# Sixteen-head windowed attention: probabilities turned by the DMA engines instead of TensorE, and the joints between stages reordered

## The diff under test

- The normalized probabilities (128x640, bf16) are turned by a transposing DMA from SBUF to SBUF, issued by SyncE after the normalization; the five TensorE transposes and the ScalarE copy of each item are gone. The product with V comes four items after the scores, where it came two after. There are four buffers on either side where there were two.
- Loads of the residual rows and two of the four stores of the transformed rows go from SyncE's queue to ScalarE's.
- The residual (x times one factor plus one addend) was computed by GpSimd; now VectorE's output additions take the factor in the first addition and the addend in the last.
- In the first stage the loads come in another order, and the first transforms stand partly in the middle of a projection.
- Between the gate and the down projections the last group's products change places, its product with u and its transform are taken in halves as they come ready, and the pair steps are ordered two at a time and start earlier.

```diff
-        ebuf = [tmp[:, 0:640], tmp[:, 640:1280]]
-        atbuf = [tmp[:, 1280:1920], tmp[:, 1920:2560]]
+        ebuf = [tmp[:, k * 640:(k + 1) * 640] for k in range(4)]
+        atbuf = [xtra[:, k * 640:(k + 1) * 640] for k in range(3)] + [mx[:, 3200:3840]]
...
+        FT = [{}, {}]
+        for th, counts in ((0, {4: (0, 2), 5: (0, 2), 6: (0, 2), 7: (2, 2), 8: (2, 2), 9: (0, 2)}),
+                           (1, {19: (2, 2), 20: (2, 2), 21: (2, 2), 22: (2, 2)})):
+            f = 0
+            for u, two in counts.items():
+                for part in range(2):
+                    FT[part][u] = [(th, f + k) for k in range(two[part])]
+                    f += two[part]
...
+        def in_twos(quads):
+
+            todo = []
+            for k in quads:
+                j = JORDER[k]
+                todo += [(p, k) for p in ([(j, 16 + j)] if k < 8 else []) + late[k] + ([] if k < 8 else [(j, 16 + j)])]
+                todo += [(p, k) for p in [(32 + j, 48 + j), (j, 32 + j), (16 + j, 48 + j)]]
...
+                yield two, plan_pairs(two), [q for q in quads if all(q != x for y, x in todo)]
...
             load_x(0)
             sy.dma_start(out=identb_s, in_=identb_d).then_inc(d_ident, 16)
             load_x(1)
+            load_x(2)
+            load_x(3)
+            for dst, src in ((vecs_s, vecs_d), (identf_s, identf_d), (ones_s, ones_d), (h128_s, h128_d)):
+                sy.dma_start(out=dst, in_=src).then_inc(d_const, 16)
             sy.dma_start(out=xtra.bitcast(F32), in_=loraA_d).then_inc(d_loraA, 16)
-            load_x(2)
-            for dst, src in ((vecs_s, vecs_d), (h128_s, h128_d), (identf_s, identf_d), (ones_s, ones_d)):
-                sy.dma_start(out=dst, in_=src).then_inc(d_const, 16)
-            load_x(3)
+            sy.wait_ge(d_w[0], 16)
+            load_x(4)
             load_ropes(0)
-            sy.wait_ge(d_w[0], 16)
-            for n in range(4, 8):
+            for n in range(5, 8):
...
-            for th in range(2):
-                sy.wait_ge(v_fw, 16 * (th + 1))
-                for kh in range(2):
-                    c = (2 * kh + th) * 4096
-                    sy.dma_start(out=x1scr_d[:, c:c + 4096], in_=fw_home(th, kh)).then_inc(d_x1s, 16)
+            sy.wait_ge(v_fw, 16)
+            for kh in range(2):
+                c = 2 * kh * 4096
+                sy.dma_start(out=x1scr_d[:, c:c + 4096], in_=fw_home(0, kh)).then_inc(d_x1s, 16)
...
-            def load_acc(tt):
-                if tt < 6:
-                    sy.wait_ge(t_pj, 96 + 20 + 4 * (tt // 2) + 4)
-                else:
-                    sy.wait_ge(t_sc, 96)
-                sy.dma_start(out=acc_row(tt), in_=xs_d[512 + tt * 128: 640 + tt * 128, :]).then_inc(d_acc[tt], 16)
-
-            for j in range(16):
-                store_sums(j)
-            load_acc(0)
-            load_acc(1)
-            store_sums(16)
-            load_acc(2)
-            load_acc(3)
-            store_sums(17)
-            for tt in range(4, 8):
-                load_acc(tt)
...
+            def turn_probs(I):
+                sy.wait_ge(v_nrm, I + 1)
+                if I >= 4:
+                    sy.wait_ge(t_av, I - 3)
+                sy.dma_start_transpose(out=atbuf[I % 4].rearrange("p (k q) -> p k q", q=128),
+                                       in_=ebuf[I % 4]).then_inc(d_tr[I % 4], 16)
+
+            sy.wait_ge(g_lora, 1)
+            sy.wait_ge(t_bc, 12)
+            for I in range(128):
+                turn_probs(I)
+                if I - 5 in T_SLOT:
+                    store_sums(T_SLOT.index(I - 5))
+            sy.wait_ge(t_sc, 128)
+            sy.wait_ge(d_x1s, 64)
+            sy.dma_start(out=yq[:, 0:8192], in_=x1scr_d[:, 0:8192]).then_inc(d_x1l[0], 16)
             sy.wait_ge(t_av, 128)
-            sy.wait_ge(d_x1s, 64)
-            sy.dma_start(out=yq, in_=x1scr_d).then_inc(d_x1l, 16)
+            sy.dma_start(out=yq[:, 8192:16384], in_=x1scr_d[:, 8192:16384]).then_inc(d_x1l[1], 16)
...
-                if k == 28:
-                    for tt in range(8):
-                        gp.wait_ge(d_acc[tt], 16)
-                        gp.wait_ge(v_x2, 12)
-                        gp.tensor_scalar(acc_row(tt), acc_row(tt), stat(onep_s, tt), stat(nmr_s, tt),
-                                         op0=ALU.mult, op1=ALU.add).then_inc(g_acc, 1)
+                    if j == NT0:
+                        gp.wait_ge(d_ts[2], 16 * NT0)
+                        gp.memset(loraA_s, 0.0).then_inc(g_zero, 1)
+                        gp.wait_ge(g_zero, 3)
+                        gp.dma_start(out=loraA_s.rearrange("p (d c) -> p d c", c=128)[:, :, 0:64],
+                                     in_=loraA_d.rearrange("p (d c) -> p d c", c=64)).then_inc(d_loraO, 16)
...
                         t.matmul(bank, h_at(seg, d, (i % 4) * 128, 128),
                                  wslot(("v", hg, d // 8))[:, (d % 8) * 512:(d % 8 + 1) * 512], start=(d == 0), stop=False)
+                        if d == 7 and between:
+                            between()
...
-            def turn_probs(I):
-                t.wait_ge(v_nrm, I + 1)
+            def mix(I):
+                hg, qt, hh = item(I)
+                t.wait_ge(d_tr[I % 4], 16 * (I // 4 + 1))
                 if I >= 2:
                     t.wait_ge(a_ao, I - 1)
                 else:
                     t.wait_ge(a_x1, 32)
-                for k in range(5):
-                    mm = t.transpose(ptv[I % 2].bitcast(BF16)[:, k * 128:(k + 1) * 128],
-                                     ebuf[I % 2][:, k * 128:(k + 1) * 128], identb_s)
-                mm.then_inc(t_tr, 1)
-
-            def mix(I):
-                hg, qt, hh = item(I)
-                t.wait_ge(a_at, I + 1)
                 if I % 32 == 0:
                     t.wait_ge(a_v, 12 * (hg + 1))
                 for k in range(5):
                     mm = t.matmul(ptv[I % 2][:, 384:512], v_at(hg, qt + k, hh * 128, 128),
-                                  atbuf[I % 2][:, k * 128:(k + 1) * 128], start=(k == 0), stop=(k == 4))
+                                  atbuf[I % 4][:, k * 128:(k + 1) * 128], start=(k == 0), stop=(k == 4))
                 mm.then_inc(t_av, 1)
...
+                def transforms(part):
+                    for th, f in FT[part].get(u, []):
+                        first_transform(th, f)
+
+                project(u, lambda: transforms(0))
                 if u in turn_after:
                     turn(turn_after[u])
-                if 4 <= u < 12:
-                    first_transform(0, 2 * (u - 4))
-                    first_transform(0, 2 * (u - 4) + 1)
-                if 19 <= u < 23:
-                    for k in range(4):
-                        first_transform(1, 4 * (u - 19) + k)
+                transforms(1)
...
-                if S >= 1:
-                    turn_probs(S - 1)
-                if S >= 2:
-                    mix(S - 2)
+                if S >= 4:
+                    mix(S - 4)
             out_rank(0)
-            turn_probs(127)
-            mix(126)
-            for k in range(4):
-                out_last(k)
-            mix(127)
-            for k in range(4, 16):
+            for k in range(16):
+                if k < 8 and k % 2 == 0:
+                    mix(124 + k // 2)
                 out_last(k)
...
             def g_close(n):
+                if n == NG - 1:
+                    t.wait_ge(a_sg, 3 * n + 3)
+                    t.wait_ge(v_sg, 4 * n + 4)
+                    t.wait_ge(v_g22, n + 1)
+                    product(t_g, bg["E"], n, "p4", raw_w("g", n, 3), xt4, False)
+                    product(t_g, bg["A"], n, "p3", s_g[:, 3072:4096], b22, False)
+                    return
...
+            def last_transform(j):
+                n = NG - 1
+                t.wait_ge(v_z, 2 * n + j + 1)
+                t.wait_ge(a_zh, 4 * n + j - 1)
+                t.matmul(pj[j % 2], h128_s, zg_at(n, j % 2, (j // 2) * 512, 512), start=True, stop=True).then_inc(t_hz, 1)
+
+            for n in range(NG):
+                u_open(n)
                 if n >= 1:
                     g_close(n - 1)
-                if n < NG:
-                    u_middle(n)
-                    g_open(n)
+                u_middle(n)
+                g_open(n)
                 if n >= 1:
                     second_transform(n - 1, 0)
-                if n < NG:
-                    u_close(n)
+                u_close(n)
                 if n >= 1:
                     second_transform(n - 1, 1)
-                if n < NG:
-                    g_middle(n)
+                g_middle(n)
+            last_transform(0)
+            g_close(NG - 1)
+            for j in range(1, 4):
+                last_transform(j)
...
             def add_first(k):
                 og, tt = divmod(k, 8)
                 v.wait_ge(t_o1, k + 1)
                 if og == 0:
-                    v.wait_ge(g_acc, tt + 1)
-                else:
```

(203 more changed lines are left out.)

122 lines of the change are left out of this document (52 added, 70 removed).

## The computation

```python
xn = layernorm(x)                                   # x: (2, 4096, 2048)
# attention branch
h = xn * rsqrt(mean(xn*xn) + 1e-6) * norm_w
Q, K, V = (h @ W.T + h @ A.T @ B.T / 16 for each)   # 16 heads of 128, low rank 16
Q, K = rope(Q), rope(K)
scores = Q @ K.T / sqrt(128)                        # valid: j <= i and j >= i - 511
attn = softmax(scores + mask)
out = attn @ V
out = out @ wo.T + out @ oA.T @ oB.T / 16
# feed-forward branch
u = fwht(xn * SU_ug) / 64                           # Walsh-Hadamard, 2048
z = silu(u @ W_gate.T * s_g) * (u @ W_up.T * s_u)   # 8192 wide
y = (fwht(z * SU_dp) / 64) @ W_down.T * s_d
result = x + (xn + out) + y
```

## Where the time went without the edit

| what | value |
|---|---|
| median of 3 runs | 2039.74 us (2036.59 to 2406.38) |
| the profiled execution's own time | 2039.13 us |
| its span (slowest core) | 2037.6 us |
| spans of the 8 cores | 2027.6 to 2037.6 us |
| TensorE busy | 1946.4 us, 96% of the span |
| VectorE busy | 1291.2 us, 63% |
| ScalarE busy | 743.6 us, 36% |
| chain of waits, share on TensorE | 90% |
| TensorE busy from 0 to 130 us | 90.34 us |
| TensorE busy from 210 to 700 us (items) | 484.61 us of 490 |
| ScalarE copies of the turned probabilities | 128, mean 693 ns |
| DMA share from 210 to 700 us | 0.48 |
| granted TensorE clock, by core | 0.987 to 0.991 of full speed |

### One profiled run, no edit

How to read it: one execution, slowest core, us unless ns; L and a number is a source line. 1 busy time by engine, 2 the same in 40 slices (tenths; PEclk the granted TensorE clock), 3 DMA queues, 4 the chain that set the end, 5 groups by cost and what they waited for, 6 DMA issues and landing times.

```text
span 2037.6 us, 32201 instructions; the slowest of 8 cores (2027.6 to 2037.6 us)
## 1 busy us (share of the span) xinstructions
PE 1946.4 (96%) x10088; PEld 925.5 (45%) x10088; DVE 1291.2 (63%) x2602; ACT 743.6 (36%) x1340; POOL 154.5 (8%) x250
## 2 busy tenths in 40 slices
PE   4888999999998998999999999999999799999999
PEld 2443455555554553444444444444444344444444
DVE  6583774674765655566668766776686598492127
ACT  3663565665664550333333333333333300000000
POOL 2000000000002100000000000000000000110010
PEclk9899999999999999999999999999999999999999
DMA  9342743642536339997779877987775788747946
GB/s 251 80 110 63 154 85 68 120 94 58 117 76 178 87 68 268 186 179 153 145 145 200 177 148 147 212 169 148 147 149 119 184 190 154 222 158 151 243 150 222
DMA packets 76117, 304.43 MB, mean 149 GB/s; under 512 B 7920, under 2 KB 13424, under 8 KB 57520
## 3 DMA queue, kind: packets, MB, share of 16 engines
q0 software_dynamic: 35568, 193.21, 50.3%
q1 hardware_dynamic: 40384, 109.15, 16.0%
HBM read 399.07 MB, written 62.91 MB: 227 GB/s over the span
## 4 chain that ended last, share of the span: by engine, by line
PE 90%; DVE 3%; DMA 3%; issue 2%; ACT 1%; DVEq 0%; SPq 0%; ACTq 0%; POOLq 0%
PE sc L1011 30%; PE pj L877 12%; PE sc L1140 9%; PE tv L1011 8%; PE pj L869 8%; PE pj L1140 4%; PE tv L1140 4%; PE pj L957 4%; PE tv L904 2%; PE tv L914 2%; PE sc L892 1%; PE pj L1085 1%; DMA ao<-xs 1%; DMA war<-wsum 1%; PE pj L980 1%
## 5 line engine op out<-in xcount | busy, mean ns | idle before, releaser
L877 PE MATMUL pj<-hreg,war 128*128 128x512 bf16 x1280 | 291.3, 381 | 6.9 <-ACT tmp L1677 6.9
L877 PEld LDWEIGHTS pj<-hreg,war 128*128 128x128 bf16 x1280 | 122.6, 98 | 151.7 <-issue 10.6
L869 PE MATMUL pj<-war,hreg 128*128 128x512 bf16 x768 | 175.7, 382 | 0.6 <-ACT tmp L1677 0.5
L1011 PE MATMUL sc<-yq,war 128*128 128x512 bf16 x768 | 176.2, 379 | 0.0
L1708 ACT COPY tmp<-tv 128x640 bf16<-128x640 bf16 x128 | 88.7, 693 | 158.4 <-PE tv L904 153.3
L1291 DVE CUSTOM_DVE_ANT_0 sc<-sc,mx 128x640 f32<-128x640 f32 x128 | 106.2, 830 | 56.2 <-PE sc L894 52.8
L1011 PE MATMUL sc<-yq,mx 128*128 128x512 bf16 x512 | 120.9, 379 | 0.0
L1701 ACT ACTIVATE tmp<-sc,smax_s 128x640 bf16<-128x640 f32 x128 | 101.9, 796 | 46.8 <-DVE smax_s L1291 45.3
L1011 PEld LDWEIGHTS sc<-yq,war 128*128 128x128 bf16 x768 | 75.2, 98 | 90.6
L869 PEld LDWEIGHTS pj<-war,hreg 128*128 128x128 bf16 x768 | 73.9, 99 | 88.9 <-issue 4.9
L1792 ACT COPY ao<-sc 128x512 f32<-128x512 f32 x96 | 56.4, 587 | 154.3 <-PE sc L1011 154.3
(11 more groups left out here) (354 smaller groups left out, 3621.9 us busy)
## 6 DMA issues: line engine op xcount, KB each, us to landing
war<-wupT POOLq DMA_DIRECT2D x32, 1024.0 KB, 9.6
war<-wgT POOLq DMA_DIRECT2D x32, 1024.0 KB, 10.4
war<-wsum POOLq DMA_DIRECT2D x32, 1024.0 KB, 6.4
war<-wdB POOLq DMA_DIRECT2D x24, 1024.0 KB, 8.7
xtra<-wdT POOLq DMA_DIRECT2D x34, 512.0 KB, 7.4
wsum<-xtra SPq DMA_DIRECT2D x34, 512.0 KB, 2.9
hreg<-xs SPq DMA_DIRECT2D x9, 1024.0 KB, 8.0
war<-wqT POOLq DMA_DIRECT2D x8, 1024.0 KB, 8.8
```

Source lines behind the costliest of these rows:

```text
L869: t.matmul(bank, h_at(seg, d, (i % 4) * 128, 128), wslot(("v", hg, d // 8))[:, (d % 8) * 512:(d % 8 + 1) * 512], start=(d == 0), stop=False)
L877: t.matmul(bank, wslot(w)[:, d * 256 + (i % 2) * 128: d * 256 + (i % 2) * 128 + 128], h_at(seg, d), start=(d == 0), stop=False)
L1011: mm = t.matmul(bank, left[:, d * 128:(d + 1) * 128], right[:, d * 512:(d + 1) * 512], start=(first and d == 0), stop=(d == 7), skip_group ...
```

## Measured

New time over old: 1.0062, so slower.

The changed kernel takes 2052.09 us (median of 15 runs, 2043.39 at best) against 2039.84 us for the kernel before in the same sessions. The ratio is 1.0062, with a 95% interval of 1.0036 to 1.0089: slower by 0.4 to 0.9%, where 2.5% less was forecast. In some executions the cores of a die are slowed as a whole, whatever the kernel; the ratios, and the medians from here on, leave these out (2049.95 us for the changed kernel, 11 runs; 2040.0 us for the kernel before, 10 runs in the sessions of the last experiments).

What follows compares the result with a forecast made beforehand. TensorE was taken to bound the 128 items. Gains of 36 (transposes), 10, 4 and 6 us (joints) sum to 56, less 4 for contention, 52: from 2040 to 1988 us, 8 times in 10 between 1964 and 2035 us.

Steps and rivals of the forecast that it cites:

- The transposes hold TensorE 0.28 us an item: In the 128 items, five transposes per item hold TensorE, which sets the time; removing them gains 36 us, all on the path.
- A turned tile lands in 2 to 5 us: Each item's 160 KB transposing DMA takes 2 to 5 us, covered because products with V come over 12 us later.
- The bound of 4.2 us: In the items, the turning's latency was taken as covered as long as each turn takes under one item, 4.2 us.
- The row priced: The plain 512 KB store landing in 2.6 us, taken as the nearest row for a turned tile of 160 KB.
- 4 us for more contention: Deduction of 4 us from the summed gains of 56 us, leaving 52 us.
- The rival: In SyncE's single queue, 5 us transposing DMAs set the items' period: about 2084 us; slower by over 2% had chance 0.13.
- The joints: Shorter waits at the down projection, last items and first stage gain 10, 4 and 6 us.
- The wait of 5.4 us at the last items: A single wait at the last items, claimed to go as the products lag further, gaining 4 us.

## Looking back

### Why the prediction was wrong

The main cause of the measured outcome is the turning of the probabilities by DMA. Two orders came along with it: a reload of the low-rank matrix stands ahead of loads that TensorE waits for, and the transformed rows are stored late, which hurts with TensorE turning only. With both put right, the kernel takes 2039.5 us with the DMA turning and 2027.5 us with TensorE's transposes, against 2040.0 us before. So the other parts of the change are worth some 12 us, the turning takes 12 us away instead of giving 36 (5 us of it in the mean of the cores' spans, the rest because the slowest core counts), and the two orders, with the DMA turning, take another 10: 2050.0 us (17 by the reload's place alone).

- *The transposes hold TensorE 0.28 us an item, all on the path, 36 us in 128 items.* The size was right where the DMA engines have room: the period of an item fell from 4.50 to 4.22 us, and items 32 to 95 took 15 us less of the 18 that 64 items would give (11 us less where the turning alone differs). It failed for the other 64 items. Items 0 to 31 took 5.7 us more and items 96 to 127 14 us more, because the product with V had to wait for turned tiles, 32.0 us in all on the slowest core.
- *A turned tile lands in 2 to 5 us and the lag of four items hides it, as long as one takes under 4.2 us.* This is the step that failed: the landing time of a turned tile. The median over the quiet middle, 330 to 570 us, was 4.6 us, inside the range. But beside 3.5 MB of weights the first tile took 28.70 us, and between 570 and 690 us, when 8 MB of residual rows and the weights of the output projection come in, the median was 8.6 us and the latest took 34.5 us. The bound of 4.2 us was not the right one either: in the middle one tile took 17.7 us, and TensorE waited 1.5 us in all from 240 to 600 us, since the lag of four items hides some 15 us (the first tile was issued at 209.98 us, and TensorE went on until 225.2 us). What costs is a tile later than that lag, and the lag hides less where items are shorter: a tile that took 14.6 us cost 4.5 us in the last output additions. The row priced was that of 512 KB in 2.6 us, a store of 144 packets; a turned tile goes in 640 of 256 bytes, and while weights were loading they went one for one with the weights' 8 KB packets. The engine time was given no price: by the plain store's 1.3 us of all 16 engines for 512 KB it would be 0.4 us for 160 KB, and it was 1.08 us.
- *4 us for more contention.* Contention was the main term: 32.0 us of waits for turned tiles and 22.2 us for W_o on the slowest core. The DMA share from 570 to 690 us went from 0.51 to 1.01, and the long waits also lower TensorE's clock: the granted clock in that stretch was 0.88, where it was 0.97 before. The prediction had no term for that.
- *The rival: turning sets the period, 5.0 us an item.* This didn't happen either; the queue kept up at 4.22 us. The time was lost at three places, items 0 to 3, items 96 to 111 and the last output additions, and not at every item.
- *The joints: 10 us at the down projection, 4 at the last items, 6 in the first stage.* The first stage gave 8.7 us and the joint ahead of the down projection 6.5 us (its wait went from 14.8 to 6.5 us). That 6.5 us is not all net: with both orders right the down projection behind it took 406.8 us with TensorE turning and 402.7 us with the DMA, where it took 400.8 before. The last output additions took 7.0 us more: that loss stays when only the turning differs (53.5 against 46.5 us), so it is the turning's too. The wait of 5.4 us at the last items did go, but not because the products lag further: with TensorE turning, at the old lag of two, items 96 to 103 take 27.4 us as well, where before they took 35.0. In the kernel before, VectorE's normalization there took 8.63 us instead of the usual 0.39, and ended within 0.2 us of GpSimd's residual:

```profile
647.73 10.16 POOL L778 TENSOR_SCALAR hreg<-hreg,onep_s,nmr_s 128x2048 f32<-128x2048 f32 x5
649.44 8.63 DVE L1299 TENSOR_SCALAR tmp<-tmp,smax_s 128x640 bf16<-128x640 bf16 x1
```

  The change moved the residual from GpSimd to VectorE's additions, and the long normalization is gone in the kernels that have this and TensorE's turning. No run moved the residual alone. This part and the first stage are most of what the rest of the change is worth, 15 us for the mean core and 12 for the slowest.
- *Not foreseen: two orders that came along with the turning.* The staging buffer moved onto the low-rank matrix, which then had to be cleared and reloaded, in GpSimd's queue ahead of the second W_o group. TensorE waited 5.7 to 22.2 us for that group, by core. Moving only the reload behind it took the kernel from 2050.0 to 2033.3 us. The wait needs the turning and the residual loads as well: with TensorE's transposes, or without the residual loads, it is absent though the reload stays in place. The other order, the store of the transformed rows from ScalarE's program after item 1, costs about 12 us if TensorE turns (items 0 to 31 take 155.8 us with it and 143.1 without), but putting it right gains nothing if the DMA engines turn, as the first turned tile is later still: with the store put back alone the kernel took 2053.1 us (two runs), 3 us more, and that isn't explained.
- *The metric.* The mean core gained 1 us over all runs (5.7 in the profiled one). The waits differ in length from core to core, so the cores of a run lie 36 us apart, where they lay 12 apart before, and the slowest one sets the time. The prediction took one core's sum for that of all.

### What to carry to other kernels

Work moved from a compute engine to DMA is paid in DMA engine time and in packets, so price it in the fullest stretch of the DMA profile, not in the median one: here the plan held where the share was 0.45 before and late tiles stayed within the lag, and broke where several loads of a megabyte stood beside it. A transfer of many small packets is late by the number of its packets, and a lag hides the median landing and not the latest. When a new user takes a buffer, follow what the buffer's old user now has to do, and whose queue that work stands in. If the metric is the slowest core, a gain that comes with waits of different length on each core has to be bigger than the spread that they add.

### What was not expected of the hardware

- A transposing DMA of 128x640 bf16, SBUF to SBUF, took 1.08 us of all 16 DMA engines and landed in 4.6 us at a DMA share of 0.74; alone it took 0.80 us and landed in 2.6. The first one beside three megabyte loads took 28.70 us, while those loads themselves landed in about 16 us, hardly other than before (17.4 us for two of them). There the small transfer suffers, not the large one.
- The packets show why. From 217 to 225 us in the changed kernel the weights (q0), the store of the transformed rows (q10) and the turned tile (q1) moved the same number of packets, of 8 KB, 8 KB and 256 bytes:

```profile
q0 software_dynamic: 102, 0.83, 76.2%
q10 hardware_dynamic: 99, 0.81, 23.9%
q1 hardware_dynamic: 99, 0.03, 2.4%
```

- Large loads can suffer too, if small packets stand ahead of them in their own queue: beside the turning and the residual rows, a 256 KB reload in small packets (2125 packets in its queue from 640 to 670 us) took 33.6 us and the megabyte loads of W_o behind it 31.7 us; with the reload moved behind them they took 10.5 us.
- After a wait of 13.9 us for a tile, 16 matmuls of 128x512 took 4.47 us where 3.62 us is usual; with TensorE turning and both orders right there was no such wait, and the granted clock from 205 to 345 us was 1.00.
